# A fused transformer round: V copies moved from ScalarE to VectorE, ScalarE's K and context copies reordered, PSUM banks reassigned

## The edit

V's eight copies out of PSUM (64x256 each) are issued by VectorE, after the last two GELU products and before the fourth tile's denominators. ScalarE copies K directly behind Q, and the context copies come behind K. The PSUM banks are dealt anew to all uses. VectorE makes the low part of L3's projection (`projected_low`) after one GELU product in place of two. No arithmetic is changed.

```diff
--- before.py
+++ after.py
@@ -685,10 +685,10 @@
         T = range(ST)
         front_pe = Done(sem("front_pe"), ["ex", "up0", "up1", "xr0", "xr1", "q0", "q1", "v0", "v1", "k0", "k1"])
         front_dve = Done(sem("front_dve"), ["ex", "up0", "up1", "stat0", "aggr0", "norm0", "beta", "stat1", "aggr1", "norm1",
-                                            "xs0", "xs1", "xl0", "xl1"])
+                                            "xs0", "xs1", "xl0", "xl1", "v0", "v1"])
         front_pool = Done(sem("front_pool"), ["eps0", "rstd0", "eps1", "rstd1",
                                               "sh0", "sh1"])
-        front_act = Done(sem("front_act"), ["xh0", "xh1", "q0", "q1", "v0", "v1", "k0", "k1"])
+        front_act = Done(sem("front_act"), ["xh0", "xh1", "q0", "q1", "k0", "k1"])
         bias_pool = Done(sem("bias_pool"), ["mk0", "mk1", "mk2", "mk3"])
         first_pe = Done(sem("first_pe"), ["sc0"])
         first_dve = Done(sem("first_dve"), ["add0", "max0"])
@@ -718,10 +718,10 @@
         rear_act = Done(sem("rear_act"), ["x2t0", "x2t1", "h1", "g2", "pj"])
 
         bank_of = dict(
-            y2r0=0, y2r1=3, ex=2, wo0=1, wo1=0, yr0=2, yr1=0, x2r0=1, x2r1=0, ta0=0, tb0=3, up0=2, up1=1,
-            ta1=3, tb1=1, proj=0, g1=2, hr0=1, hr1=3, g2=2, w1_0=1, w1_1=3, w1_2=2, w1_3=1, ta2=3, tb2=2, w1_4=0, w1_5=3,
-            w2a_0=0, w2a_1=1, xr0=3, xr1=2, ta3=1, tb3=0, w1_6=3, w1_7=2, q0=0, q1=1, v0=2, v1=0, k0=3, k1=1,
-            w2b_0=2, resp0=0, resp1=3, w2b_1=0, ct0=3, ct1=1)
+            y2r0=0, y2r1=2, ex=3, wo0=1, wo1=0, yr0=2, yr1=0, x2r0=3, x2r1=0, ta0=1, tb0=0, up0=2, up1=3,
+            ta1=1, tb1=2, proj=0, g1=3, hr0=2, hr1=1, g2=2, w1_0=3, w1_1=1, w1_2=2, w1_3=1, ta2=2, tb2=3, w1_4=0, w1_5=2,
+            w2a_0=3, w2a_1=1, xr0=0, xr1=2, ta3=1, tb3=3, w1_6=1, w1_7=0, q0=3, q1=1, v0=2, v1=3, k0=1, k1=2,
+            w2b_0=3, resp0=0, resp1=2, w2b_1=0, ct0=2, ct1=1)
 
         def rb(use):
 
@@ -826,7 +826,7 @@
 
             def context(i, s, j):
                 if i == 0:
-                    pe.wait_ge(front_act.sem, front_act.at("v1", s))
+                    pe.wait_ge(front_dve.sem, front_dve.at("v1", s))
                     if not (isinstance(s, int) and s == 0):
                         pe.wait_ge(att_act.sem, att_act.at("cu1", s - 1))
                 pe.wait_ge(att_act.sem, att_act.at(f"tb{i}", s))
@@ -1047,7 +1047,7 @@
                 if att: context(3, j, j)
                 if front:
                     project_f("q", wqh, wql, front_act, f, j)
-                    project("v", wvh, wvl, front_act, f, j)
+                    project("v", wvh, wvl, front_dve, f, j)
                     project_f("k", wkh, wkl, front_act, f, j)
                 if post: ff2(1, 0, p, j)
                 if front: scores_ready(0, f)
@@ -1151,6 +1151,15 @@
                 for c in range(KC):
                     dve.wait_ge(front_act.sem, front_act.at(f"xh{c}", s))
                     v.tensor_tensor(xl[:, c, :], xt[:, c, :], xh[:, c, :].bitcast(F32), ALU.subtract).then_inc(*front_dve.step(f"xl{c}"))
+
+            def values(s):
+                for b in range(2):
+                    dve.wait_ge(front_pe.sem, front_pe.at(f"v{b}", s))
+                    ps = rb(f"v{b}").rearrange("p (i m t w) -> p i m t w", i=2, t=2, w=DH)
+                    for h in range(TILE_B):
+                        for t in range(2):
+                            last = v.tensor_copy(vbd[t * S:(t + 1) * S, 2 * b:2 * b + 2, :, h, t, 0:DH], ps[h * S:(h + 1) * S, :, :, t, :])
+                    last.then_inc(*front_dve.step(f"v{b}"))
 
             def out_proj(s):
 
@@ -1237,9 +1246,9 @@
                 if post: h_low(p)
                 if front: stats(tok, fst[:, 0], fmv[:, 0], front_dve, 0, f, (front_dve.sem, front_dve.at("up1", f)))
                 if att: softmax(3, j)
-                if post: ff(range(0, 2), p)
+                if post: ff(range(0, 1), p)
                 if rear: projected_low(r)
-                if post: ff(range(2, HF), p)
+                if post: ff(range(1, HF), p)
                 if front:
                     times_gamma(f)
                     plus_beta(f)
@@ -1253,6 +1262,7 @@
                 if front: x_low(f)
                 if att: denominators(1, j); denominators(2, j)
                 if post: ff(range(HF + 2, FC), p)
+                if front: values(f)
                 if att: denominators(3, j)
                 if post: ff2b(0, p)
                 if rear: response(r)
@@ -1305,15 +1315,6 @@
                     for g in range(GRP):
                         last = fn(kbd[:, m, g, :], rb(f"k{m}"), ACT.Identity, bias=kbias[:, m, g:g + 1], scale=par[:, g:g + 1])
                     last.then_inc(*front_act.step(f"k{m}"))
-
-            def values(s):
-                for b in range(2):
-                    act.wait_ge(front_pe.sem, front_pe.at(f"v{b}", s))
-                    ps = rb(f"v{b}").rearrange("p (i m t w) -> p i m t w", i=2, t=2, w=DH)
-                    for h in range(TILE_B):
-                        for t in range(2):
-                            last = fn(vbd[t * S:(t + 1) * S, 2 * b:2 * b + 2, :, h, t, 0:DH], ps[h * S:(h + 1) * S, :, :, t, :], ACT.Copy)
-                    last.then_inc(*front_act.step(f"v{b}"))
 
             def y(s):
                 for b in range(2):
@@ -1372,8 +1373,9 @@
                 if front: x_high(f)
                 if post: ff(HF + 2, p); ff(HF + 3, p)
                 if front: queries(f)
+                if front: keys(f)
                 if att: context(j)
-                if front: values(f); keys(f); exp(0, f)
+                if front: exp(0, f)
 
             rnd(-1, True, False, False, False)
             rnd(0, True, True, False, False)
```

## What the kernel has to compute

```python
# L0: adapter with an expert per sequence, then layer norm
h = gelu(x @ down_W.T + down_b); h = h @ expert_W[id] + expert_b[id] + emb[id]
x = ln(h @ up_W.T + up_b + x) * gamma + beta
# L1: conditioned transformer block, 16 heads of 16, f32
x = ln(x) * (1 + scale[t]) + shift[t]
q, k, v = x@Wq+bq, x@Wk+bk, x@Wv+bv
p = softmax(where(mask, -inf, q@k.T/4 + bias))      # bias: 128 x 16 x 64 x 64
x = x + (p @ v) @ Wo + bo
x = x + gelu2((ln(x)*g2+beta2) @ W1 + b1) @ W2 + b2   # width 1024, gelu2(z)=z*sigmoid(1.702z)
# L2: rotate groups of 4 features by theta and phi
# L3: x + strength * response(x @ basis), strength from a small gate on the mean of x
```

## Baseline

| what | value |
|---|---|
| time, median of 3 | 1229.01 us |
| profiled execution, its time / its span | 1227.66 us / 1225.8 us |
| TensorE (PE) busy | 1079.3 us, 88% |
| VectorE (DVE) busy | 900.8 us, 73% |
| ScalarE (ACT) busy | 610.5 us, 50% |
| GpSimd (POOL) busy | 616.2 us, 50% |
| chain that ended last | PE 58%, ACT 14%, issue 10%, DVE 5% |
| of it, K copies kbd L1306 / V copies vbd L1315 | 7% / 3% |
| PE idle before MATMUL L824 (probability transposes) | 29.0 us, of it 11.3 us by DVE tok L1106 |
| PE idle before the scores L810 | 11.2 us |

### Profiler output for the unedited kernel

The page is one execution under the profiler, slowest core; times in us unless marked ns, Lnnn a source line. Parts: engine busy times, 40 slices in busy tenths (PEclk is TensorE's granted clock), DMA queues, the critical chain, the costliest instruction groups (busy, mean ns, idle before and its releaser), DMA issues.

```text
span 1225.8 us, 22715 instructions
## 1 busy us (share of the span) xinstructions
PE 1079.3 (88%) x7664; PEld 703.7 (57%) x7664; DVE 900.8 (73%) x1824; ACT 610.5 (50%) x1094; POOL 616.2 (50%) x594
## 2 busy tenths in 40 slices
PE   5799555799999999999999999999999999999985
PEld 2455444475656565666656666666666666666552
DVE  6766536596969696969696978787879787878543
ACT  3344142555555555555555656565555556464340
POOL 2213364647473737373838374738374746544100
PEclk9955576899999999999999999999999999999997
DMA  6322301111121212121212020202020202020000
GB/s 224 108 86 86 129 5 41 63 41 48 40 72 39 73 39 73 39 73 39 73 39 73 23 89 21 90 21 90 21 90 21 81 30 73 17 68 18 18 1 35
DMA packets 27767, 70.72 MB, mean 58 GB/s; under 512 B 4884, under 2 KB 11608, under 8 KB 27736
## 3 DMA queue, kind: packets, MB, share of 16 engines
q1 hardware_dynamic: 25688, 68.22, 16.6%
q0 software_dynamic: 2048, 2.10, 0.8%
HBM read 59.82 MB, written 10.49 MB: 57 GB/s over the span
## 4 chain that ended last, share of the span: by engine, by line
PE 58%; ACT 14%; issue 10%; DVE 5%; POOL 1%; POOLq 0%; DVEq 0%; ACTq 0%
PE ps_l L966 13%; PE ps_l L950 11%; ACT kbd L1306 7%; PE ps_s L810 5%; PE ps_l L917 5%; PE ps_l L893 4%; PE ps_l L824 4%; ACT vbd L1315 3%; PE ps_o L836 3%; PE ps_l L979 2%; PE ps_l L940 2%; PE ps_l L930 2%; PE ps_l L881 1%; PE ps_l L871 1%; ACT ctok L1290 1%
## 5 line engine op out<-in xcount | busy, mean ns | idle before, releaser
L966 PE MATMUL ps_l<-big,w 128*128 128x512 f32 x512 | 231.0, 599 | 5.8 <-DVE xin L1220 2.3
L1433 POOL TENSOR_TENSOR fs<-fs,mx 128x1024 f32<-128x1024 f32 x64 | 127.2, 1987 | 145.2 <-DVE mx L1081 145.2
L966 PEld LDWEIGHTS ps_l<-big,w 128*128 128x128 f32 x512 | 94.4, 190 | 119.9 <-issue 106.9
L1285 ACT ACTIVATE ptr<-ps_l 128x512 f32<-128x512 f32 x128 | 71.4, 598 | 155.9 <-PE ps_l L824 155.9
L1428 POOL TENSOR_TENSOR fs<-fs,maskneg 128x1024 f32<-128x1024 f32 x64 | 134.1, 2120 | 0.0
L1172 DVE SCALAR_TENSOR_TENSOR big<-tz 128x512 f32<-128x512 f32 x128 | 119.8, 964 | 16.1 <-ACT tz L1334 15.7
L1280 ACT ACTIVATE fs<-fs 128x1024 f32<-128x1024 f32 x64 | 67.7, 1058 | 118.9 <-POOL fs L1433 118.4
L1182 DVE SCALAR_TENSOR_TENSOR yt<-ps_l,cols,yt 128x512 f32<-128x512 f32 x32 | 24.0, 751 | 109.3 <-PE ps_l L966 109.3
L1333 ACT ACTIVATE tz<-ps_l,tanh_b 128x512 f32<-128x512 f32 x128 | 87.9, 687 | 32.9 <-PE ps_l L950 22.2
L1079 DVE TENSOR_TENSOR fs<-ps_s,fs 128x1024 f32<-128x1024 f32 x64 | 77.5, 1211 | 34.8 <-PE ps_s L810 34.8
L824 PE MATMUL ps_l<-ident,fs 128*128 128x128 f32 x512 | 73.8, 284 | 29.0 <-DVE tok L1106 11.3
(11 more groups left out here) (238 smaller groups left out, 2301.8 us busy)
## 6 DMA issues: line engine op xcount, KB each, us to landing
fs<-in_fside SPq DMA_DIRECT2D x64, 512.0 KB, 4.4
xin<-in_x SPq DMA_DIRECT2D x32, 512.0 KB, 3.6
out<-xin SPq DMA_DIRECT2D x16, 512.0 KB, 2.6
w<-in_w SPq DMA_DIRECT2D x2, 1024.0 KB, 7.3
gel<-gout SPq DMA_DIRECT2D x16, 128.0 KB, 1.7
gcur<-gel SPq DMA_DIRECT2D x16, 128.0 KB, 2.0
wsel<-in_expert_w,gnow POOLq DMA_INDIRECT x64, 3.9
mask<-in_mask SPq DMA_DIRECT2D x1, 512.0 KB
```

The source lines that it names most:

```text
L966: last = mm(ps[:], w2[:, f, m * P:(m + 1) * P], big[:, f, :], start=(f == first), stop=(f == end - 1))
L1433: gp.tensor_tensor(fs[i][:], fs[i][:], mx[:, i, :].unsqueeze(2).to_broadcast([P, H, S]), ALU.subtract).then_inc(*by_pool[i].step(f"sub{i}"))
```

## A guess before measuring

TensorE was taken to bound the rounds; 0.4 + 0.5 + 0.5 + 0.3 - 0.6 = 1.1 us a round, over fourteen rounds 15.4 us plus about 1 us elsewhere, gave 1229.0 - 16.5 = 1212.5 us, range 1204 to 1224.

## On the chip

New time over old: 0.9866, so faster.

The changed kernel takes 1212.82 us (median; 1212.25 to 1213.03) against 1229.07 us for the kernel before, measured beside it. The ratio is 0.9866 with a 95% interval of 0.9849 to 0.9883: 16.25 us faster. Its profiled execution has a span of 1210.8 us, the one of before 1225.8 us.

What follows compares the result with a forecast made beforehand.

Steps and rivals of the forecast that it cites:

- The K wait: End of a round: ScalarE may begin K's copies at 844.8 instead of 845.21 us, 0.4 us less of TensorE's wait.
- V on VectorE: V's eight copies on VectorE, 0.41 us per PSUM read, cost about 3 us and fit into its 6.18 us idle.
- The feared way to the slower side: V's strided copies beside GpSimd take 0.9 us each, delaying W2: 1.2 us lost a round, 1248 us; slower's chance 0.04.
- The banks' gains: First probability transposes avoid the bank of L3's second transposes, 0.5 us; second tile's last await one VectorE sum, 0.5 us.
- The banks' costs: Gate's second matmul waits 0.3 us for VectorE's h; W1's parts 3 and 6 wait 0.1 and 0.2 for ScalarE.
- The low part: The low part of L3's projection comes before TensorE needs it, saving 0.3 us a round.
- The step from the round to the whole: Fourteen rounds with all parts at 1.1 us give 15.4 us; the other front rounds give about 1 us.

## Looking back

### Why the prediction was right in its time, and where its terms were off

The prediction was 1212.5 us with a range of 1204 to 1224; measured are 1212.82 us, 16.25 us faster. The main cause: TensorE bounds the repeated round, and the change takes 1.13 us of waiting out of it (62.90 to 61.77 us from one response matmul to the next). The twelve such intervals make 13.45 us of the 15.0 by which the profiled span shrank. Done alone, the new banks take out 0.54 us a round, V's copies on VectorE 0.40, and the earlier low part 0.35; together 1.13, since the low part is worth only 0.16 beside the new banks (measured by putting it back in the changed kernel). So no single one of the three parts is the cause, and by the beat the largest is the bank table; the medians of the three kernels (1225.65, 1223.98 and 1224.7 us against 1230.45) are too close together to rank them.

**The K wait: 0.4 us predicted, 0.40 measured.** With V's copies on VectorE, K's copies ahead of the context copies, and nothing else changed, the kernel took 1223.98 us against 1230.45, and TensorE's wait for K's copies fell from 1.4 to 1.0 us. V's share of the critical chain, 3 us of copies a round, was never to be won: K's copies cannot start before K's matmuls end, and they take 5.46 us themselves. The prediction had K's copies held "behind context and V"; the context copies had little part in it. In the kernel before, V's copies start 1.74 us behind V's first matmul with the context copies ahead of them, and 1.61 us on VectorE with none ahead, so context held them by about 0.1 of the 0.43 us by which K's copies started too late. With the context copies put ahead of K's again the changed kernel took 1213.13 us and the round stayed as it was.

**V on VectorE: about 3 us predicted, 3.49 measured,** 422 ns a copy (416 to 428) against 379 ns on ScalarE. It fits, with 0.5 us left before W2 needs the bank. The feared way to the slower side, copies slowed by GpSimd's work, did not happen: GpSimd's addition to xin, which runs meanwhile, takes 2.40 us in both kernels. The Trainium skill, VectorE: DVE Perf Modes, section "Why PSUM operands drop a tier", says that float32 operands in PSUM stay in the plain mode, since the fast one needs both SBUF read ports. The narrow spread of the copies (416 to 428 ns) beside an unchanged addition fits that, but no run here isolates it. The Trainium skill, Perfetto Trace Analysis, section "Optimizing Scalar/DVE Operations", puts the fixed cost of a PSUM access at about 125 ns on VectorE and 51 ns on ScalarE. The trace agrees in sign: VectorE's whole copies are the longer ones, by 43 ns here, and the measurement decides.

**The banks' gains: 0.5 + 0.5 us predicted, 0.38 + 0.59 measured.** The first half of the first tile's probability transposes no longer needs the bank that ScalarE still empties; the second half still does and waits 0.25 us for it, so the gain stayed under 0.5:

```profile
794.35 0.60 PE L824 MATMUL ps_l<-ident,fs 128*128 128x128 f32 x4
795.20 0.71 PE L824 MATMUL ps_l<-ident,fs 128*128 128x128 f32 x4 [0.25 <-ACT ht L1340]
```

The second tile's transposes now wait for one of VectorE's sums and not for both. They are not free of waits either: they start 1.19 us behind the matmuls before them, against 0.97 before, right after ScalarE's exponentials end (797.81 us; they start at 797.94).

**The banks' costs: mis-sized.** The prediction had 0.3 us before the gate's second matmul, 0.1 before W1's part 3 and 0.2 before part 6 (W1 is multiplied in eight parts, 0 to 7), together 0.6. Measured are 0.36, 0.23 and about 0.5, together 1.1. The step that failed is the sizing of a new wait. As idle times the forecasts were near: the profile shows 0.30 us before the gate and 0.25 before part 6. But TensorE's groups overlap when nothing holds them, and a stall loses that overlap too. In the kernel before, part 6 starts 0.79 us behind transposes that are shown as 1.04 us long:

```profile
833.09 1.04 PE L824 MATMUL ps_l<-ident,fs 128*128 128x128 f32 x8
833.88 0.71 PE L950 MATMUL ps_l<-hh,w1h 128*128 128x512 f32 x2
```

So the wait that the profile shows as 0.25 us cost 0.50: with part 6 moved to a bank that is free by then, and two entries moved with it (part 7 and V's first half), the kernel took 1206.05 us and the round 61.28 us. Before the gate the overlap is only 0.06 us (it starts 1.03 us behind scores shown as 1.09 us long), and the shown 0.30 cost 0.36.

**The low part: 0.3 us predicted, 0.35 alone, 0.16 in the changed kernel.** The prediction added this term to the banks' as if they were independent. The kernel with the new banks alone shows that they are not: it already reaches part 4 0.98 us behind the transposes in place of 1.31, with the low part at its old place. In that kernel VectorE starts the low part 0.70 us sooner after the response (31.80 against 32.50 us), while TensorE comes to the third tile's transposes only 0.37 us sooner. Why VectorE gains more than TensorE was not isolated.

**A gain that the prediction missed: 0.3 us before W2.** The new table takes W2's first sum out of the bank that ScalarE reads W1's part 4 from. From part 4 to W2 it is 3.17 us before and 2.89 after, and 2.90 with the banks changed alone.

So the sum came out at 1.13 us a round where 1.1 was forecast, but partly by luck: the costs were 0.5 us too small, the low part's term was 0.14 too large, and the missed gains, 0.3 before W2 and about 0.3 where the banks bring part 4 nearer, made up for it. The step from the round to the whole had luck in it too: the prediction counted fourteen rounds with all parts, but the loop (rounds 2 to 14) has thirteen. The medians differ by 16.25 us, close to the 16.5 that were forecast; the spans of the two profiled executions differ by 15.0.

### What to carry to other kernels

Where one engine bounds a pipelined loop, compare the starts of its groups in two traces, from one fixed event of the round to the next; that table books every gain and loss, and its last row is the change of the beat. A stall of a pipelined TensorE costs more than its idle time in the profile: here 0.25 us more behind the probability transposes and 0.06 behind the scores, which is how far the groups overlap when nothing holds them. So removing a short wait altogether is worth more than shortening a longer one, and a new wait of 0.2 us is not free. In a table of shared banks ask of each use who reads the one before it and when, and look for two uses whose readers differ: moving three entries here, to free one use, was worth 0.5 us a round, more than the 0.4 us of taking 2.7 us of work off ScalarE.

### What was not expected

- The cost of a short stall. Two places show it, start to start: part 4 behind the transposes 1.31 us with a shown wait of 0.27, and 0.82 in the changed kernel, where none is shown; part 6 behind the transposes 1.32 us with 0.25, and 0.82 with its bank free.
- The chain that ended last changed its face without a change of the bound. Before, it is 58% TensorE; in the changed kernel its line on the page reads:

```profile
POOL 30%; issue 29%; PE 16%; DVE 9%; ACT 3%; POOLq 1%; DVEq 0%; ACTq 0%
```

GpSimd's busy time is 616.2 us before and 616.3 us after. In the changed kernel, moving three bank entries of TensorE's results and nothing else won 0.5 us a round, with the chain's shares nearly as in this line, so the path through GpSimd did not bound the round. How the chain came to be followed that way stays open.
